# Eight-expert loop: the down products of two tiles together, their 48-row rests in the two row halves of the array

### What does this kernel compute?

```python
# D = 256, E = 8 experts, K = 2, H = 176, HS = 352; x: (T, D), T = 2048
logits = x @ gate_w
scores = softmax(logits)
topk_w, topk_idx = top_k(scores, K)
comb[t, topk_idx[t]] += topk_w[t]
g = silu(einsum('td,edh->teh', x, w_gate)) * einsum('td,edh->teh', x, w_up)
routed = einsum('teh,ehd,te->td', g, w_down, comb)
shared = silu(x @ sw_gate) * (x @ sw_up) @ sw_down
out = routed + shared
```

### What was edited?

The hidden rows of an odd tile are written at the end of their 256 columns instead of the start, so that after the turn an even tile's 48 rest rows lie in partitions 0 to 63 and an odd tile's in partitions 64 to 127, zeros around them. Down products are made for two tiles at once, in every even step: both products of 128 rows, then both rests, each on 64 partitions of its own half and into a PSUM bank of its own. The loaded weights are cut to match, so each expert's down weights are loaded in four parts instead of two. ScalarE copies the rest weights of each odd tile to a fixed place (copy_rest), and evicts both results of a pair in the even step. The buffers of hidden rows become four, the PSUM banks for turned tokens two.

```diff
@@ -22,6 +22,7 @@
 L1_TILES = 2 * NT + 8 - 1
 RING = 3
 O_RING = 5
+H_RING = 4
 GQ = 4
 QK_COLS = D + D // GQ
 NEG = -1e30
@@ -1712,12 +1713,12 @@
         o_slots = {f"o_out{i}": 16 * len(range(i, tiles, O_RING)) for i in range(O_RING)}
         super().__init__(
             c, "top_two", ln, experts, 2, w, None, const, carve, y_in0=per_slot, y_in1=per_slot, y_in2=per_slot,
-            y_turned=tiles, y_set=tiles, gu=tiles, silu=tiles, h_clear=RING, h_done=tiles, h_turned=tiles,
-            ht_set=tiles, down=tiles, o_set=tiles, **o_slots, gathered0=32,
+            y_turned=tiles, y_set=tiles, gu=tiles, silu=tiles, h_clear=H_RING, h_done=tiles, h_turned=tiles,
+            ht_set=tiles, rest_set=tiles // 2, down=tiles, o_set=tiles, **o_slots, gathered0=32,
             gathered1=32, gathered2=32, gathered3=32, added1=NT, added2=NT, s_prod=n, s_silu=n, s_mul=n, s_down=n,
             s_added=2 * NG)
         (y_in0, y_in1, y_in2, self.y_turned, self.y_set, self.gu, self.silu, self.h_clear, self.h_done,
-         self.h_turned, self.ht_set, self.down, self.o_set, *self.o_out, g0, g1, g2, g3, added1,
+         self.h_turned, self.ht_set, self.rest_set, self.down, self.o_set, *self.o_out, g0, g1, g2, g3, added1,
          added2, self.s_prod, self.s_silu, self.s_mul, self.s_down, self.s_added) = self.more
         self.added = [added1, added2]
         self.y_in, self.gathered = [y_in0, y_in1, y_in2], [g0, g1, g2, g3]
@@ -1725,8 +1726,10 @@
         r = carve
 
         take = lambda free: [r.take(free) for _ in range(RING)]
-        self.y, self.yt, self.g, self.h = take([D]), take([FT, P]), take([self.hidden]), take([2 * P])
+        self.y, self.yt, self.g = take([D]), take([FT, P]), take([self.hidden])
+        self.h = [r.take([2 * P]) for _ in range(H_RING)]
         self.ht = take([2, P])
+        self.odd_rest = [r.take([D]) for _ in range(2)]
         r = Carve(c.cx)
         self.sg = [r.take([512]) for _ in range(2)]
         self.sh = [r.take([512]) for _ in range(3)]
@@ -1734,8 +1737,8 @@
 
         self.back = [c.yn, Carve(c.region["w"], weights.end).take([NT, D])]
         self.gu_bank = [c.bank[i] for i in range(RING)]
-        self.y_bank = [c.bank[i][:, 0:D] for i in (3, 6, 7)]
-        self.ht_bank, self.o_bank = c.bank[4][:, 0:D], c.bank[5][:, 0:D]
+        self.y_bank = [c.bank[i][:, 0:D] for i in (3, 6)]
+        self.ht_bank, self.o_bank = c.bank[4][:, 0:D], [c.bank[i][:, 0:D] for i in (5, 7)]
         self.row_bank = c.bank[2]
 
 
@@ -1829,7 +1832,7 @@
             j = k % RING
             pe.wait_ge(self.y_in[j].sem, self.y_in[j].at(16 * (k // RING + 1)))
             for f in range(FT):
-                mm = pe.transpose(self.y_bank[j][:, P * f:P * f + P], self.y[j][:, P * f:P * f + P], c.identf[:, :])
+                mm = pe.transpose(self.y_bank[k % 2][:, P * f:P * f + P], self.y[j][:, P * f:P * f + P], c.identf[:, :])
             mm.then_inc(self.y_turned.sem, 1)
 
         def up(k):
@@ -1842,7 +1845,7 @@
             mm.then_inc(self.gu.sem, 1)
 
         def turn_h(k):
-            j = k % RING
+            j = k % H_RING
             pe.wait_ge(self.h_done.sem, self.h_done.at(k + 1))
             if k:
                 pe.wait_ge(self.ht_set.sem, self.ht_set.at(k))
@@ -1850,14 +1853,24 @@
                 mm = pe.transpose(self.ht_bank[:, P * f:P * f + P], self.h[j][:, P * f:P * f + P], c.identf[:, :])
             mm.then_inc(self.h_turned.sem, 1)
 
-        def down(k):
-            j, own = k % RING, owner.pop(k)
-            pe.wait_ge(self.ht_set.sem, self.ht_set.at(k + 1))
-            if k:
-                pe.wait_ge(self.o_set.sem, self.o_set.at(k))
-            pe.matmul(self.o_bank, self.ht[j][:, 0, :], w.wd0[:, bass.ds(own * D, D)], start=True, stop=False)
-            pe.matmul(self.o_bank, self.ht[j][:, 1, :], w.wd1[:, bass.ds(own * D, D)], start=False, stop=True)\
-                .then_inc(self.down.sem, 1)
+        def down(*ks):
+
+            pe.wait_ge(self.ht_set.sem, self.ht_set.at(ks[-1] + 1))
+            if ks[0]:
+                pe.wait_ge(self.o_set.sem, self.o_set.at(ks[0]))
+            for k in ks:
+                odd = k % 2
+                pe.matmul(self.o_bank[odd], self.ht[k % RING][:, odd, :], w.wd_full[odd][:, bass.ds(owner[k] * D, D)],
+                          start=True, stop=False, skip_group_check=True)
+            if len(ks) > 1:
+                pe.wait_ge(self.rest_set.sem, self.rest_set.at(ks[1] // 2 + 1))
+            for k in ks:
+                odd = k % 2
+                half = slice(64 * odd, 64 * odd + 64)
+                own = owner.pop(k)
+                rest = self.odd_rest[k // 2 % 2][half, :] if odd else w.wd_rest[half, bass.ds(own * D, D)]
+                pe.matmul(self.o_bank[odd], self.ht[k % RING][half, 1 - odd, :], rest, start=False, stop=True,
+                          skip_group_check=True).then_inc(self.down.sem, 1)
 
         def step(k):
             if k + 2 < self.tiles:
@@ -1867,8 +1880,8 @@
             if k + 2 < self.tiles:
                 owner[k + 2] = self.tile_owner(pe, k + 2)
             turn_h(k)
-            if k:
-                down(k - 1)
+            if k and k % 2 == 0:
+                down(k - 2, k - 1)
 
         assert w.shared_tiles == 3
         pe.wait_ge(self.counters.sem, self.counters.at(2))
@@ -1922,12 +1935,22 @@
             act.wait_ge(self.down.sem, self.down.at(k + 1))
             if k >= O_RING:
                 act.wait_ge(self.o_out[j].sem, self.o_out[j].at(16 * (k // O_RING)))
-            act.activation(self.o[j], self.o_bank, ACT.Copy).then_inc(self.o_set.sem, 1)
+            act.activation(self.o[j], self.o_bank[k % 2], ACT.Copy).then_inc(self.o_set.sem, 1)
+
+        def copy_rest(k):
+            own = self.tile_owner(act, k)
+            if k >= 4:
+                act.wait_ge(self.down.sem, self.down.at(k - 3))
+            act.activation(self.odd_rest[k // 2 % 2][64:P, :], w.wd_rest[64:P, bass.ds(own * D, D)], ACT.Copy)\
+                .then_inc(self.rest_set.sem, 1)
 
         def step(k):
             if k + 1 < self.tiles:
                 silu(k + 1)
-            if k:
+            if k % 2:
+                copy_rest(k)
+            elif k:
+                out(k - 2)
                 out(k - 1)
 
         m = w.shared_tiles
@@ -1938,6 +1961,7 @@
         for n in range(m, 2 * m):
             shared_silu(n)
         silu(0)
+        act.wait_ge(self.owners.sem, self.owners.at(1))
         self.every_tile(step)
         out(self.tiles - 1)
         for n in range(2 * m, 4 * m):
@@ -1964,12 +1988,13 @@
         def set_y(k):
             j = k % RING
             dve.wait_ge(self.y_turned.sem, self.y_turned.at(k + 1))
-            dve.tensor_copy(self.yt[j].rearrange("p f t -> p (f t)"), self.y_bank[j]).then_inc(self.y_set.sem, 1)
+            dve.tensor_copy(self.yt[j].rearrange("p f t -> p (f t)"), self.y_bank[k % 2]).then_inc(self.y_set.sem, 1)
 
         def mul(k):
             j = k % RING
             dve.wait_ge(self.silu.sem, self.silu.at(k + 1))
-            dve.tensor_tensor(self.h[j][:, 0:self.hidden], self.gu_bank[j][:, self.hidden:2 * self.hidden], self.g[j],
+            at = (2 * P - self.hidden) * (k % 2)
+            dve.tensor_tensor(self.h[k % H_RING][:, at:at + self.hidden], self.gu_bank[j][:, self.hidden:2 * self.hidden], self.g[j],
                               ALU.mult).then_inc(self.h_done.sem, 1)
 
         def step(k):
@@ -1995,7 +2020,7 @@
         for n in range(3, 6):
             shared_mul(n)
         shared_add(1)
-        dve.wait_ge(self.h_clear.sem, self.h_clear.at(RING))
+        dve.wait_ge(self.h_clear.sem, self.h_clear.at(H_RING))
         for k in range(2):
             set_y(k)
         mul(0)
@@ -2404,7 +2429,9 @@
         self.shared_tiles = -(-self.shared // P)
         r = Carve(c.region["w"])
         self.wgu = r.take([FT, self.experts * 2 * self.hidden])
-        self.wd0, self.wd1 = r.take([self.experts * D]), r.take([self.experts * D])
+        self.rest = self.hidden - P
+        self.wd_full = [r.take([self.experts * D]) for _ in range(2)]
+        self.wd_rest = r.take([self.experts * D])
         self.sg, self.su, self.sd = r.take([FT, self.shared]), r.take([FT, self.shared]), r.take([self.shared_tiles, D])
         self.end = r.at
         self.loaded = c.sem(name + "_loaded")
@@ -2413,7 +2440,7 @@
     def gpsimd(self, pool):
 
         self.ln.normed(pool, NT - 1)
-        pool.memset(self.wd1, 0.0).then_inc(self.padded, 1)
+        pool.memset(self.wd_rest, 0.0).then_inc(self.padded, 1)
 
     def rows(self, j):
         return min(P, self.shared - P * j)
@@ -2423,20 +2450,22 @@
         if self.ln is not None:
             self.ln.normed(sp, NT - 1)
         full = self.shared // P
-        rest = self.hidden - P
+        rest = self.rest
         by_expert = lambda v: v.rearrange("p (e d) -> p e d", d=D)
```

(8 more changed lines are left out.)

### What did one profiled run look like?

How to read it: one execution, slowest core, us unless ns; L and a number is a source line. 1 busy time by engine, 2 the same in 40 slices (tenths; PEclk the granted TensorE clock), 3 DMA queues, 4 the chain that set the end, 5 groups by cost and what they waited for, 6 DMA issues and landing times.

```text
span 1902.1 us, 34429 instructions
## 1 busy us (share of the span) xinstructions
PE 1784.1 (94%) x12406; PEld 1130.8 (59%) x12406; DVE 1132.9 (60%) x2233; ACT 803.9 (42%) x1469; POOL 552.9 (29%) x937
## 2 busy tenths in 40 slices
PE   7799999999989999898999999999888999998997
PEld 4334444344469999466999946677543444445774
DVE  6688888888362222776222265744546888836444
ACT  3277777777632322113233211222133676652221
POOL 2322222222221211462121140167242222121670
PEclk9599999999999999989999999999986999999999
DMA  3312222221220000301000050123422121001234
GB/s 112 92 55 60 66 55 56 55 66 45 94 74 23 28 24 21 106 1 55 23 26 26 20 195 1 55 83 104 135 82 64 23 44 32 13 1 55 92 103 147
DMA packets 83176, 114.81 MB, mean 60 GB/s; under 512 B 16808, under 2 KB 61000, under 8 KB 82760
## 3 DMA queue, kind: packets, MB, share of 16 engines
q1 hardware_dynamic: 71880, 82.22, 15.4%
q0 software_dynamic: 11136, 30.42, 5.0%
HBM read 78.33 MB, written 33.69 MB: 59 GB/s over the span
## 4 chain that ended last, share of the span: by engine, by line
PE 78%; DVE 11%; DMA 3%; issue 2%; POOL 2%; ACT 1%; SPq 0%; POOLq 0%; DVEq 0%; ACTq 0%
PE psum L1595 14%; PE psum L1110 11%; PE psum L1094 9%; PE psum L1607 7%; PE psum L1839 5%; PE psum L1055 4%; PE psum L1810 4%; DVE region_a L843 4%; PE psum L1821 2%; PE psum L1858 2%; PE psum L1859 2%; PE psum L1040 2%; PE psum L969 1%; PE psum L1079 1%; PE psum L2286 1%
## 5 line engine op out<-in xcount | busy, mean ns | idle before, releaser
L843 DVE TENSOR_REDUCE region_a<-psum 128x1 f32<-128x640 f32 (+7 forms) x576 | 529.0, 954 | 103.4 <-PE psum L1063 47.5
L947 ACT ACTIVATE region_w<-psum 128x512 f32<-128x512 f32 x864 | 465.4, 601 | 202.4 <-PE psum L1094 198.9
L770 POOL TENSOR_SCALAR_AFFINE_SELECT region_w<-region_w 128x512 f32<-128x512 f32 x192 | 121.8, 635 | 441.7 <-ACT region_w L947 440.0
L1110 PE MATMUL psum<-region_w,region_a 128*32 128x512 f32 (+3 forms) x2304 | 246.8, 501 | 2.2 <-POOL region_w L770 1.2
L1694 DVE TENSOR_TENSOR region_a<-psum,region_a 128x512 f32<-128x512 f32 x76 | 52.5, 691 | 295.9 <-PE psum L1595 295.9
L1094 PE MATMUL psum<-y_norm,region_a 51*128 51x512 bf16 (+1 forms) x612 | 212.0, 389 | 2.9 <-DMA y_norm<-region_a 1.2
L1476 POOL DMA_INDIRECT region_a<-token_rows,region_a x116 | 113.7, 980 | 159.4 <-DVE region_a L1452 82.3
L1094 PEld LDWEIGHTS psum<-y_norm,region_a 51*128 51x128 bf16 (+1 forms) x612 | 55.0, 96 | 161.0 <-ACT region_w L947 116.0
L1595 PEld LDWEIGHTS psum<-region_a,ctx 128*128 128x128 f32 x1280 | 145.9, 192 | 2.5 <-DVE region_a L1669 1.6
L1595 PE MATMUL psum<-region_a,ctx 128*128 128x128 f32 x1280 | 146.3, 275 | 1.1 <-DVE region_a L1669 1.1
L1607 PE MATMUL psum<-region_w,region_a 128*128 x608 | 137.7, 380 | 1.4 <-ACT region_a L1631 1.4
(11 more groups left out here) (239 smaller groups left out, 3064.4 us busy)
## 6 DMA issues: line engine op xcount, KB each, us to landing
y_norm<-a_q SPq DMA_DIRECT2D x132, 64.0 KB
token_rows<-y_norm SPq DMA_DIRECT2D x16, 512.0 KB, 4.8
y_norm<-answer_rows SPq DMA_DIRECT2D x16, 512.0 KB, 6.0
y_norm<-b_q SPq DMA_DIRECT2D x36, 128.0 KB
region_w<-in_f_wg SPq DMA_DIRECT2D x8, 512.0 KB, 3.8
region_w<-in_f_wu SPq DMA_DIRECT2D x8, 512.0 KB, 3.8
region_w<-in_f_wd SPq DMA_DIRECT2D x1, 4096.0 KB, 14.8
region_w<-answer_rows SPq DMA_DIRECT2D x8, 512.0 KB, 8.5
```

What stands on the lines that cost most here:

```text
L770: pool.affine_select(p, p, pattern=[[0, GQ], [1, P]], channel_multiplier=-1, base=0, compare_op=ALU.is_ge, fill=0.0)\
L843: dve.tensor_reduce(dst, src, AX_X, ALU.max, negate=True).then_inc(self.ring_done.sem, 1)
L947: act.activation(self.p[col % P_RING][:, :, i % 4, :], c.bank[ST_BANKS[s % 3]].rearrange("p (h t) -> p h t", h=GQ), ACT.Exp, scale=self.sc ...
L1110: mm = pe.matmul(c.bank[ACC_BANK][32 * h:32 * h + 32, P * lo:512], self.vp[slot][:, j, :], self.p[col % P_RING][:, h, lo:4, :], start=(j = ...
```

### How fast was the old version?

| | us |
|---|---|
| median of 3 executions | 1917.1 |
| lowest, highest | 1910.89, 1919.61 |
| span of the profiled execution | 1902.1 |
| its TensorE busy | 1784.1 (94%) |
| its VectorE, ScalarE, GpSimd busy | 1132.9, 803.9, 552.9 |
| line 1839 (up), 312 matmul instructions | 107.8 |

### Did it help?

Change in run time: +0.91%.

The changed kernel takes 1928.03 us (median of 4, 1925.43 to 1933.35), the kernel before beside it 1915.28 us (4 runs): 12.7 us less. The ratio estimated from the runs is 1.0091, 95% interval 1.0058 to 1.0125; that of the two medians, 1.0067, lies inside it. The change made the kernel slower.

A forecast was written before the change was run, and what follows sets the result against it. The prediction took GpSimd's chain of gathers and stores, 2.57 us a tile, to bound the loops, so TensorE's saving counted for nothing. Later starts of 1.6 us a loop, 3 us in all, gave 1920 us, range 1911 to 1928.

The forecast's parts named there:

- TensorE's gain does not become time: Eight-expert loop: a pair saves at most one product of 0.43 us, 16.4 us for both loops, but buys waits for gathered tokens.
- GpSimd is just as full as TensorE, 2.57 us a tile: Eight-expert loop: GpSimd's 31 gathers take 2.57 us a tile, slower than TensorE's step of 2.49 us.
- The first store is late by about 2 us, 1.6 us a loop after what the lead absorbs: Loop start: first tile's rows leave 1.63 + 0.43 us later, about 2 us; estimated loss 1.6 us a loop, 3 in all.
- the lead: TensorE's three tiles of lead in the loop, nearly spent at the end; what is left may absorb up to half a microsecond.
- Behind the start, GpSimd keeps its pace: Middle of the loop: everything behind the late first store only shifts, GpSimd staying at 2.57 us a tile; no further loss.
- the strongest way to the other side: GpSimd waits in each pair: 0.4 us for 38 pairs plus 3 us, about 1935 us; slower by over 0.5% had chance 0.11.
- The end of the loop costs nothing: From the last tile's turn to the loop's end: the prediction had no term for a loss there.
- ScalarE's copies and the longer weight loads are off the path: ScalarE's new copies and the longer weight loads in the loop: off GpSimd's path, no time added.

### Why was the prediction wrong?

The main cause: pairing holds back the even tile's result by a step, and GpSimd, which gathers and stores in one fixed order at its own full pace, waits for it. The order alone, with nothing of the row halves, made the kernel slower by 12.2 us (1925.87 against 1913.72), nearly as much as the whole change (1928.03 against 1915.28); moving GpSimd's stores two tiles back in its order, with all of the change in place, took that wait away and brought the kernel back to 1913.69. The forecast was 1920 us, 3 us of loss, with a range to 1928; the loss was 12.7.

- *TensorE's gain does not become time.* Right, and the gain is smaller than its bound. A pair was to save at most one product of 0.43 us. The pair's two rests do run at once, but the period of two steps without a wait, read from the chain of the changed kernel with those later stores, is 4.90 us (the chain below) against 2 x 2.49 = 4.98: 0.08 us saved, since at the change between 128-row and 64-row products TensorE's weight loads stand idle for 0.33 us each way.
- *GpSimd is just as full as TensorE, 2.57 us a tile.* Right: with the stores moved back TensorE had the shorter step, but from the first gather behind a store to the last GpSimd still took 2.57 us a tile in the first loop (1265.27 to 1339.79 us, 29 tiles), and the kernel was no faster than before.
- *The first store is late by about 2 us, 1.6 us a loop after what the lead absorbs.* Right in kind: GpSimd waited 4.00 us for the first result instead of 1.75, and the stretch to the first gather behind a store grew by 1.05 and 2.51 us. That the sum, 3.56, is near the 3 forecast is luck: the first loop began at the full clock (granted 1.00 in its first 4.3 us, against 0.60 before) and gained about 1.2 us by it on the first product "up" (1.45 us against 2.61). With the order alone, where both loops began partly at the lower clock as before, the starts lost 2.55 and 2.27 us.
- *Behind the start, GpSimd keeps its pace.* This is the step that failed. The prediction took GpSimd's 2.57 us a tile as the pace of the middle, put the loss there at nothing, and never added up the way from a gather over the pair to the even tile's store: landing, turn, up, turn of hidden rows, four down products, eviction. The trace of the changed kernel has 8.16 us for it up to the gather behind that store, with three gathers in it, where GpSimd's own pace gives 3 x 2.57 = 7.71. The middle of the loop (first gather behind a store to last gather) grew by 2.88 and 5.12 us, 8.00 of the 14.59 us that the two loops lost in the trace. The prediction named this as the strongest way to the other side, with 0.4 us for each pair, and gave all that is slower by over 0.5% a chance of 0.11. The size was right, but in the first loop only every second pair waits so (0.67 to 0.74 us ahead of the store instead of 0.30), and the kernel stayed below the 1935 us of that rival.
- *The end of the loop costs nothing.* The second miss, a term left out: from the last tile's turn to the end it took 1.66 and 1.61 us longer. When the last tile's tokens are turned, the changed kernel still has five tiles' down products ahead of it instead of four; and where the turns of the last two tiles' hidden rows follow each other, no down product stands between them, so TensorE sat idle for 0.99 us; before, the down products of one tile stood there. The later stores don't touch this, and with them it stayed (10.61 and 10.66 us, against 9.01 and 9.06 before).
- *ScalarE's copies and the longer weight loads are off the path.* Consistent with the runs: with both in place and the stores later, the kernel is level with before (1913.69 against 1913.72). They were not tried alone.

The second loop of the profiled execution lost more (9.14 us) than the first (5.45). Of the 3.69 us between them 1.46 lie in the start, where only the first loop had the full clock; why the middle lost 2.24 more stays open. One gather there landed late enough to hold TensorE for 1.78 us. Ahead of one later store GpSimd stood for 1.73 us without anything in the trace that it waited for; at the same store it was 0.57 us in the kernel before and 1.59 with the order alone, so this part of the 8.00 us is not shown to be the pairs'. One execution says little; with the order alone the two loops lost 6.09 and 6.17.

### To carry to other kernels

Before work on one engine is gathered into pairs, follow the first result of the pair to the in-order queue that takes it away: whatever stands behind it in that queue, here the gather of a later tile, is held up as well. Add up the whole ring (gather, products, eviction, store, next gather), divide it by the tiles that pass the queue meanwhile, and compare it with the pace of the slowest engine; here 10.72 us over four tiles stood against 4 x 2.57 = 10.28. If the pairing is wanted, the store must first go further back in the queue; here that gave back the loss and no gain over the kernel before.

### What did the runs show of the hardware?

Two products on 64 partitions each, in the two halves of the array, do run at once, but going over from 128 rows to 64 and back costs most of what that saves. TensorE's weight loads around a pair's rests in the changed kernel, then the same place in the kernel before with the pairs alone (full-height rests):

```profile
1279.46 0.73 PEld L1863 LDWEIGHTS psum<-region_w,region_a 128*128 128x128 f32 x4
1280.53 0.18 PEld L1872 LDWEIGHTS psum<-region_w,region_a 64*128 64x128 f32 x1 [0.33 <-issue]
1280.54 0.18 PEld L1872 LDWEIGHTS psum<-region_a 64*128 64x128 f32 x1
...
1281.16 0.20 PEld L1835 LDWEIGHTS psum<-identf,region_a 128*128 128x128 f32 x2 [0.33 <-issue]
```

```profile
1285.60 0.73 PEld L1858 LDWEIGHTS psum<-region_w,region_a 128*128 128x128 f32 x4
1286.36 0.84 PEld L1862 LDWEIGHTS psum<-region_w,region_a 128*128 128x128 f32 x4
1287.22 0.35 PEld L1832 LDWEIGHTS psum<-identf,region_a 128*128 128x128 f32 x2
```

The even and the odd tile's loads start 0.01 us apart, and so do their first products (1280.53 and 1280.54); but ahead of the first the weight queue stands 0.33 us idle, and so it does ahead of the turn behind the rests; with full-height rests the loads follow within 0.03 us, while the products ahead still run. The chain of the changed kernel with later stores prices it, one pair without a wait:

```profile
1294.83 0.86 PE psum L1865 x4
1295.69 0.63 PE psum L1874 x4
1296.33 0.37 PE psum L1837 x2
1296.69 1.19 PE psum L1844 x4
1297.88 0.22 PE psum L1855 x2
1298.10 0.22 PE psum L1837 x2
1298.32 1.19 PE psum L1844 x4
1299.50 0.22 PE psum L1855 x2
```

From 1294.83 to 1299.72 it is the 4.90 us of two steps. The two rests take 0.63 us instead of 0.86, and the turn behind them 0.37 instead of 0.22: 0.08 us are left of 0.43. The Trainium skill, on the page "TensorEngine Tiling (Array Packing)", in the section "Key Properties", says that a change of the tiling mode drains TensorE. The trace agrees, with 0.33 us idle on the weight queue at each change. Into the rests TensorE also waits for ScalarE's copy in this kernel; out of them it has no wait that the kernel before lacked, and the same 0.33 us stands there.
